# One DMA transpose per group of four rows in the first half of causal attention, and W_o loads spread over all heads

**Profile.** The page is one execution under the profiler, slowest core; times in us unless marked ns, Lnnn a source line. Parts: engine busy times, 40 slices in busy tenths (PEclk is TensorE's granted clock), DMA queues, the critical chain, the costliest instruction groups (busy, mean ns, idle before and its releaser), DMA issues.

```text
span 2874.7 us, 33881 instructions; the slowest of 8 cores (2846.0 to 2874.7 us)
## 1 busy us (share of the span) xinstructions
PE 2500.7 (87%) x11456; PEld 1115.2 (39%) x11456; DVE 1147.5 (40%) x1976; ACT 636.2 (22%) x1239; POOL 321.9 (11%) x491
## 2 busy tenths in 40 slices
PE   5843579688879999999999469999999999999988
PEld 2311234233334444444444134444444444444433
DVE  2543535677767885211233133323311112113334
ACT  2443521444445553000000100002211000100000
POOL 3343420000000000100010000000000000000000
PEclk9966779799989999999999789999999999999999
DMA  9999778499999998564498997569844444425677
GB/s 161 254 166 156 133 151 231 106 137 154 158 138 157 182 169 140 87 108 76 74 203 190 230 171 156 118 129 189 185 80 74 79 76 75 79 44 125 133 155 202
DMA packets 465801, 404.50 MB, mean 141 GB/s; under 512 B 334048, under 2 KB 375008, under 8 KB 463456
## 3 DMA queue, kind: packets, MB, share of 16 engines
q0 software_dynamic: 58992, 168.38, 37.1%
q1 hardware_dynamic: 406640, 233.95, 37.0%
HBM read 413.32 MB, written 77.59 MB: 171 GB/s over the span
## 4 chain that ended last, share of the span: by engine, by line
PE 70%; DMA 12%; SPq 10%; issue 3%; DVE 3%; ACT 1%; POOL 1%; DVEq 0%; ACTq 0%; POOLq 0%
PE SD L929 12%; PE SC L929 10%; SPq L473 9%; PE SA L929 8%; PE SB L929 7%; PE SD L971 5%; PE SC L971 5%; PE SA L971 5%; PE SB L971 4%; DMA PTo<-P 4%; PE SC L863 2%; DMA dw<-wd 2%; DMA rl<-z_d 2%; PE SA L838 2%; DMA w_wqrb<-wqrb 1%
## 5 line engine op out<-in xcount | busy, mean ns | idle before, releaser
L929 PE MATMUL SD<-yT,uw 128*128 128x512 bf16 x1536 | 357.2, 382 | 0.0
L929 PE MATMUL SC<-yT,gw 128*128 128x512 bf16 x1280 | 294.0, 382 | 0.0
L929 PE MATMUL SA<-yT,gw 128*128 128x512 bf16 x1024 | 227.9, 381 | 2.1 <-DVE gw L1262 2.1
L1068 ACT ACTIVATE P<-SA,nmx 128x1024 bf16<-128x1024 f32 (+7 forms) x171 | 174.3, 1019 | 245.4 <-DVE nmx L1202 219.6
L929 PE MATMUL SB<-yT,uw 128*128 128x512 bf16 x1024 | 226.2, 379 | 0.0
L929 PEld LDWEIGHTS SD<-yT,uw 128*128 128x128 bf16 x1536 | 150.7, 98 | 181.4 <-issue 6.1
L1202 DVE TENSOR_REDUCE nmx<-SA 128x1 f32<-128x1024 f32 (+7 forms) x171 | 188.6, 1103 | 78.3 <-PE SA L838 49.3
L1273 DVE TENSOR_SCALAR dw<-dw 128x2048 bf16<-128x2048 bf16 x83 | 56.6, 690 | 365.9 <-DMA dw<-wd 365.9
L971 PE MATMUL SA<-dw,H 128*128 128x512 bf16 x616 | 143.2, 386 | 57.8 <-DVE dw L1273 57.8
L929 PEld LDWEIGHTS SC<-yT,gw 128*128 128x128 bf16 x1280 | 125.3, 98 | 151.2 <-issue 3.9
L1289 DVE SCALAR_TENSOR_TENSOR H<-SD,suT,gs 128x512 bf16<-128x512 f32 x66 | 49.5, 751 | 329.2 <-PE SD L929 329.2
(11 more groups left out here) (241 smaller groups left out, 2985.2 us busy)
## 6 DMA issues: line engine op xcount, KB each, us to landing
gw<-wg POOLq DMA_DIRECT2D x88, 512.0 KB, 5.3
uw<-wu POOLq DMA_DIRECT2D x88, 512.0 KB, 5.5
dw<-wd POOLq DMA_DIRECT2D x83, 512.0 KB, 7.7
z_d<-zy SPq DMA_DIRECT2D x72, 256.0 KB, 5.5
rl<-z_d SPq DMA_DIRECT2D x72, 256.0 KB, 6.0
zy<-y_d SPq DMA_DIRECT2D x64, 256.0 KB, 10.3
y<-rl SPq DMA_DIRECT2D x48, 256.0 KB, 5.0
wob<-wo POOLq DMA_DIRECT2D x16, 512.0 KB, 7.4
```

Of the source, the lines that this page charges most:

```text
L929: m = t.matmul(bank, wt[:, kc * 128:(kc + 1) * 128], yT[:, kc, b * 512:b * 512 + 512], start=kc == 0, stop=kc == 15)
L1068: s.activation(probs(h, i)[:, k0:k1], score_bank(st)[:, 0:k1 - k0], AF.Exp, bias=nmx[:, g % 4, c, i % 4:i % 4 + 1], accum_out=lsum[:, g % ...
```

**Timings so far.**

| | before |
|---|---|
| time, median of 3 runs | 2894.18 us |
| lowest, highest | 2892.36, 3239.3 us |
| profiled execution, time | 2876.29 us |
| its span | 2874.7 us |
| cores | 2846.0 to 2874.7 us |
| PE busy, whole span | 2500.7 us (87%) |
| DVE, ACT, POOL busy | 1147.5, 636.2, 321.9 us |

**Computes.**

```python
score = q_nope @ k_nope.T + q_rope @ k_rope.T      # per head, 16 heads of 128
attn = softmax(where(causal, score, -inf) / sqrt(d_h))
out = (attn @ v) as [2048, 16 * 128]
x = layernorm(x + out @ W_o)
x = layernorm(x + qlinear(silu(qlinear(x, wq_gate)) * qlinear(x, wq_up), wq_down))
```

**Modification.** In the first stage the four rows of a group lie side by side in one buffer (PG, 10 blocks in an even group and 26 in an odd one), and one DMA transpose moves the whole group after the last row's division. In the transposed buffer the blocks follow each other by row. A value product covers two rows by a stride over blocks, or one row at the diagonal, where it covered up to four: an even group takes 6 products for 4, an odd one 14 for 8. W_o loads are issued ahead of every second group from the third on, so one to a head. The second attention stage keeps its transposes by row.

```diff
-        PT = {}
+        PT, PG = {}, {}
         for b in range(2):
-            PT[0, b] = at("PTe0_%d" % b, TE0[b], [128, 4, 512], BF16)
-            PT[1, b] = at("PTo0_%d" % b, TO0[b], [128, 8, 512], BF16)
+            PT[0, b] = at("PTe0_%d" % b, TE0[b], [128, 10, 128], BF16)
+            PT[1, b] = at("PTo0_%d" % b, TO0[b], [128, 26, 128], BF16)
+            PG[0, b] = at("PGe0_%d" % b, PE0[b], [128, 1280], BF16)
+            PG[1, b] = at("PGo0_%d" % b, PO0[b], [128, 3328], BF16)
...
-                off = (PE0 if i < 4 else PO0)[b]
-                off += 256 * sum(r + 1 for r in range(i // 4 * 4, i))
-                P0[b, i] = at("P0_%d_%d" % (b, i), off, [128, (i + 1) * 128], BF16)
+                off = 128 * sum(r + 1 for r in range(i // 4 * 4, i))
+                P0[b, i] = PG[i // 4, b][:, off:off + (i + 1) * 128]
...
-            def transposes(g):
+            def group_transpose(g):
+
+                h, j = group_at(g)
+                q.wait_ge(gN, 4 * g + 4)
+                if h >= 2:
+                    q.wait_ge(pO, g - 3)
+                q.dma_start_transpose(PT[j, h % 2][:, :, :], PG[j, h % 2][:, :]
+                                      ).then_inc(dT0[j, h % 2], 16)
+
+            def row_transposes(g):
+
                 h, j = group_at(g)
                 for i in range(4 * j, 4 * j + 4):
                     q.wait_ge(gN, 4 * g + i % 4 + 1)
                     if i % 4 == 0:
-                        if g < NG0 and h >= 2:
-                            q.wait_ge(pO, g - 3)
-                        elif g >= NG0 + 2:
+                        if g >= NG0 + 2:
                             q.wait_ge(pO, g - 1)
-                    s = dT0[j, h % 2] if g < NG0 else dT1[i - 8]
...
-                transposes(2 * h)
+                group_transpose(2 * h)
...
-                if 1 <= gi < 16:
-                    wo_load(gi)
+                if gi >= 2 and gi % 2 == 0:
+                    wo_load(gi // 2)
...
-                c0 = max(0, kb - 4 * j) * 128
-                m = t.matmul(value_bank(g)[:, c0:512],
-                             V1[h % 2][:, kb, :] if late else V0[:, h, kb, :],
-                             probs_t(g)[:, kb, c0:512], start=kb == 0,
-                             stop=kb == 4 * j + 3)
+                r0 = max(0, kb - 4 * j)
+                if late:
+                    m = t.matmul(value_bank(g)[:, r0 * 128:512], V1[h % 2][:, kb, :],
+                                 probs_t(g)[:, kb, r0 * 128:512],
+                                 start=kb == 0, stop=kb == 4 * j + 3)
+                else:
+
+
+                    for r, n in ((0, 2), (1, 1), (2, 2), (3, 1)):
+                        if r < r0 or (r % 2 == 1 and r > r0):
+                            continue
+                        step = 4 * j + r + 1
+                        at0 = 4 * j * r + r * (r + 1) // 2 + kb
+                        m = t.matmul(
+                            value_bank(g)[:, r * 128:(r + n) * 128], V0[:, h, kb, :],
+                            PT[j, h % 2][:, at0:at0 + step * (n - 1) + 1:step, :],
+                            start=kb == 0 and r == 0, stop=kb == 4 * j + 3)
```

More of the change, by code:

```diff
@@ L294, in probs_t @@
         def probs_t(g):
-            h, j = group_at(g)
-            return PT[j, h % 2] if g < NG0 else PT1[j - 2]
+            return PT1[group_at(g)[1] - 2]
         wob = [at("wob%d" % k, HR + 4096 * k, [128, E], BF16) for k in range(16)]
@@ L416, in wait_row_transposed @@
             if g < NG0:
-                eng.wait_ge(dT0[j, h % 2], 64 * uses)
+                eng.wait_ge(dT0[j, h % 2], 16 * uses)
             else:
@@ L467, in transposes @@
                     if i % 4 == 0:
-                        if g < NG0 and h >= 2:
-                            q.wait_ge(pO, g - 3)
-                        elif g >= NG0 + 2:
+                        if g >= NG0 + 2:
                             q.wait_ge(pO, g - 1)
-                    s = dT0[j, h % 2] if g < NG0 else dT1[i - 8]
                     q.dma_start_transpose(
                         probs_t(g)[:, 0:i + 1, (i % 4) * 128:(i % 4) * 128 + 128],
-                        probs(h, i)[:, :]).then_inc(s, 16)
+                        probs(h, i)[:, :]).then_inc(dT1[i - 8], 16)
             spills(0)
@@ L491, in sync_program @@
                     head_load(h + 2, False)
-                transposes(2 * h + 1)
+                group_transpose(2 * h + 1)
             def x_load(t):
@@ L504, in sync_program @@
                 for b in range(2):
-                    q.wait_ge(dT0[j, b], 64 * (NH // 2))
+                    q.wait_ge(dT0[j, b], 16 * (NH // 2))
             q.wait_ge(pO, NG0)
@@ L528, in sync_program @@
             for h in range(NH):
-                transposes(NG0 + 2 * h)
+                row_transposes(NG0 + 2 * h)
                 if h + 2 < NH:
@@ L535, in sync_program @@
                     v_load(h + 1)
-                transposes(NG0 + 2 * h + 1)
+                row_transposes(NG0 + 2 * h + 1)
             def z_load(k, e, t):
@@ L748, in pool_program @@
                 for b in range(2):
-                    g.wait_ge(dT0[j, b], 64 * (NH // 2))
+                    g.wait_ge(dT0[j, b], 16 * (NH // 2))
             for n in range(2):
@@ L1059, in exponentials @@
                 if c == 0 and st < NS0 and h >= 2 and i % 4 == 0:
-                    s.wait_ge(dT0[i // 4, h % 2], 64 * (h // 2))
+                    s.wait_ge(dT0[i // 4, h % 2], 16 * (h // 2))
                 if c == 0 and st >= NS0 and h >= 1:
```

**Estimate beforehand.** The prediction took DMA engines (11.0 us) and a two-head chain (11.3 us) as limits, 12.3 us a head together. The stage falls from 228 to 197 us, 24 us counted: 2870 us, range 2843 to 2902 us.

**After the run.** Run time went down by 1.7%.

| | before | changed |
|---|---|---|
| time, median of 4 runs | 2893.27 us | 2844.01 us |
| lowest, highest | 2888.35, 3239.3 us | 2839.2, 3203.76 us |
| profiled execution, time | 2876.29 us | 2839.2 us |
| its span | 2874.7 us | 2837.7 us |
| cores of it | 2846.0 to 2874.7 us | 2793.1 to 2837.7 us |

The ratio of the times is 0.9834, with a 95% interval of 0.9812 to 0.9855. The two highest times belong to a slower state, which the ratio leaves out; in the changed kernel's the cores of one die were granted a clock of 0.80 and those of the other 0.94 to 0.95. The change saves about 49 us by the medians, where 24 us were forecast.

What follows compares the result with a forecast made beforehand.

Steps and rivals of the forecast that it cites:

- 24 us were forecast: First attention stage: 228 us before, 197 us after; of the 31 us difference, 24 us counted as saved.
- SyncE's queue sets the pace once the W_o loads are over: First 1024 queries' attention: eight issues of 1.3 us and three head loads of about 0.6 us fill 12.5 us a head.
- The two limits behind it: First attention stage after the change: DMA engines at 11.0 us a head, a two-head chain at 11.3 us; 12.3 us taken.
- the chain of a head's division, transfer and products: Over two heads: 13 us from value products to odd group's division, then 8 to 10 us transfer; 11.3 us a head.
- The transfer of 26 blocks: An odd group's one transpose in the first stage, estimated to land in 8 to 10 us, no longer overlapped with divisions.
- The queue's share falls to about 5 us: SyncE's queue in the first stage: two transposes a head remain on it, taking its share to about 5 us.
- The sum: First stage: 8 x 16 + 8 x 12.5 = 228 us before, 16 x 12.3 = 197 us after, 24 us counted.
- The 16 us: A head before the change while W_o loads run, two to a head: 6.2 heads in 100 us.
- the discount: Only 24 us of the 31 us counted, as the first heads overlap with filling the pipeline.
- The smaller terms: Smaller value products cost under 1 us a head on a mostly waiting TensorE.
- The way to a slower kernel that the prediction named: Big transpose lands late beside W_o loads: 15 us a head throughout, kernel 2908 us; slower by over 2%: chance 0.05.

**Why the prediction was half right.**

**The main cause.** The stage of the first 1024 queries became 46.0 us shorter (mean of the eight cores), by two parts that nearly add up. With the W_o loads spread alone its last transpose of an odd group (rows 4 to 7 of a head) came 18.7 us earlier; with one transpose to a group alone it came 26.2 us earlier (395.2 to 369.0 us), and the kernel's time fell to 0.9918 of that before, against 0.9834 for both. Spreading pays because the price of W_o loads is not linear: with row transposes a head took 12.5 us with none beside it, 13.9 us with one and 17.6 us with two. Two to a head overfill the DMA engines (107.7% of their time before), none leaves them 65% busy behind SyncE's queue. Grouping pays where the engines have room: without W_o loads a head fell from 12.5 to 9.6 us, with two loads only from 17.6 to 17.0 us. The kernel took 2844.01 us, 26 us less than the forecast of 2870 us.

**"SyncE's queue sets the pace once the W_o loads are over": right.** The queue waited at most 0.3 us for other engines in the last eight heads of the kernel before, on any core. With three loads of a head moved to ScalarE's queue, these heads went from 12.3 to 11.1 us. The DMA engine time a head was the same with a transpose to each row and with one to a group (8.0 and 8.1 us). The Trainium skill, "DMA: Bandwidth & Descriptors", section "Issuing engines are not separate DMA queues", says that DMAs issued on several engines run on the same 16 DMA engines and that a second issuer saves only the time to start them, "usually small relative to the DMA itself". The first part agrees with what the W_o loads of GpSimd cost the transposes of SyncE here; the second doesn't hold in this stage: eight issues of 1.3 us are 10 us of a head of 12.3 us.

**The two limits behind it: right in kind.** The prediction put the DMA engines at 11.0 us a head and the chain of a head's division, transfer and products at 11.3 us, and took 12.3 us for both. Measured are 11.9 us. The DMA engines were sized too low: on core 0 of the changed kernel the transposes and head loads take 9.1 us of engine time a head in the first seven heads and 8.0 us in the last eight, not 7.4 us (the row behind that figure has three head loads for 4.75 heads), and a W_o load 3.1 to 3.4 us, not 3.6 us. That is 11.4 to 12.2 us a head, and the engines are 97 to 101% busy. The transfer of 26 blocks was sized well: 8 to 10 us were assumed, and it lands in 9.2 and 10.7 us beside W_o loads. With all W_o loads moved behind the stage it lands in 5.9 us, a head takes 9.6 us, and the chain is what sets the pace. Put back into that chain, the longer landing makes an estimated 11.2 to 12.0 us a head. So both limits lie near the measured 11.9 us, and the W_o loads, beside which transfers land later, act on both. In the first seven heads SyncE's queue waited for divisions only 0.4 us of 84 us on core 0 and up to 6.7 us on the others, which speaks for the engines there; no run separates the two fully.

**"The queue's share falls to about 5 us": wrong, at no cost.** The prediction took the issues of SyncE's queue out of the way. But the issue of a 26-block transpose holds the queue for about 7.7 us in the changed kernel and about 4.1 us without W_o loads (core 0), not 1.3 us. With the even group and the head loads that is 7.7 + 1.3 + 1.9 = 10.9 us, most of a head; it shrinks when the DMA engines have less to do, so it follows them. The forecast did not suffer, as the head's 12.3 us came from the two other limits.

**The sum: the step that failed.** The prediction took 8 heads of 16 us and 8 of 12.5 us, 228 us, against 16 of 12.3 us, 197 us, and then counted only 24 us of the difference of 31 us, "as the first heads overlap with filling the pipeline". Measured, sixteen heads at the mean gap are 16 x 14.8 = 236 us before and 16 x 11.9 = 191 us after. So 8 us were missing before, 6 us were too much after, and 7 us were taken off for nothing. The 16 us came from a stretch that began at 200 us, behind the slowest head: the first gap of core 0, from 173.7 to 201.8 us, is 28 us. And the first heads are not slowed by filling: with a transpose to each row and the W_o loads out of the way they take 12.8 us, so the discount was taken off the very heads that gained most, 5.2 us each.

**The smaller terms.** That smaller value products cost nearly nothing is right: their records add up to 62.0 us of TensorE's time before and 61.2 us after (core 0). The way to a slower kernel that the prediction named, heads of 15 us throughout, did not come about; 16 x 15 = 240 us is 12 us more than 228 us, so it meant about 2906 us and not 2908 us.

**What stays open.** The eight spans fell by 39.2 us on average, 7 us less than the start of the output projection moved, while the medians of the time differ by 49 us; whether the later stages give something back was not tried. Nor was it tried which of the DMA engines, the issue that they hold up and the chain over two heads ends last in the changed stage.

**What to carry to other kernels.**

When one queue issues many small transfers and another issues loads in a burst, look at the DMA engines' share on both sides of the burst's end. Here it was above 100% on one side and 65% on the other; spreading the burst brought 18.7 us, and removing issues 26.2 us. Size each stretch from where it really begins; the slowest iterations are often the first, and whether they are slow by filling or by contention is settled by taking the other traffic away. Taking the other traffic away shows what it costs, but not which limit it acts on, as it changes the length of every transfer. Don't discount a gain for an effect that no row shows.

**What the runs showed of the hardware that was not expected.**

- The issue of a DMA transpose isn't of one price: mostly about 1.25 us for a row of 1 to 8 blocks and 1.3 us for 10 blocks, but 3.8 to 5.2 us for 26 blocks without W_o loads and 6.4 to 9.5 us beside them (core 0). Beside two W_o loads to a head the issue of one row took up to 11.60 us.
- Two W_o loads to a head lengthen the packets beside them; one to a head hardly does. On core 0 the transposes and head loads took 5.35 us of engine time for a megabyte without W_o loads (64.8% of 99.1 us for 12.01 MB), 6.99 us with two to a head (63.5% of 125.6 us for 11.41 MB), and 5.2 to 5.7 us in the changed kernel with one. A W_o load itself cost 3.8 us with two to a head (44.2% of 125.6 us for 7.71 MB, 14.7 loads of 512 KB) and 3.1 us in the first heads of the changed kernel (26.0% of 84.4 us for 7). Why was not tried.
